# Attention masks written by matmuls of 64 rows by 64 columns instead of 128 by 128

**Profiler page.** One profiled execution on the slowest core, in us unless ns is written; L12 is line 12 of the kernel. 1 busy time (PEld: TensorE's weight loads), 2 busy tenths in 40 slices (PEclk: granted clock), 3 DMA queues, 4 the chain that ended last, 5 costly groups with the idle time before them and its releaser, 6 DMA issues. The chain is left out here.

```text
span 613.0 us, 15717 instructions
## 1 busy us (share of the span) xinstructions
PE 510.4 (83%) x4582; PEld 384.4 (63%) x4583; DVE 423.2 (69%) x1147; ACT 313.0 (51%) x667; POOL 303.0 (49%) x511
## 2 busy tenths in 40 slices
PE   3473899999999999998888757979999999999910
PEld 2242566666666666665554425669999999999910
DVE  5253578888888888888541536668878887888815
ACT  2103466666666666665445514516666666666610
POOL 5423244776777776766353271523444443434445
PEclk9558899999999999999676896979999999999975
DMA  8119111222222222222010029501212112121147
GB/s 236 57 59 340 50 57 63 76 70 79 69 69 70 76 81 76 70 81 74 29 34 23 10 60 408 155 22 39 59 51 60 55 53 59 47 63 55 38 152 259
DMA packets 43235, 53.35 MB, mean 87 GB/s; under 512 B 7489, under 2 KB 35206, under 8 KB 42800
## 3 DMA queue, kind: packets, MB, share of 16 engines
q1 hardware_dynamic: 32992, 36.24, 18.3%
q0 software_dynamic: 4960, 13.82, 6.9%
q10 hardware_dynamic: 5232, 2.63, 1.5%
HBM read 26.04 MB, written 12.14 MB: 62 GB/s over the span
## 5 line engine op out<-in xcount | busy, mean ns | idle before, releaser
L615 ACT ACTIVATE prob<-st 128x768 f32<-128x768 f32 x128 | 103.9, 811 | 111.9 <-PE st L1136 109.0
L779 DVE TENSOR_REDUCE m<-mx 128x6 f32<-128x768 f32 x128 | 122.1, 954 | 53.3 <-PE mx L1132 48.6
L574 POOL DMA_INDIRECT ydram<-yo,xr x75 | 74.1, 988 | 107.4 <-ACT yo L736 104.5
L1125 PE MATMUL st<-qk 26*128 26x256 f32 (+1 forms) x512 | 59.7, 308 | 27.9 <-ACT prob L615 9.3
L1125 PEld LDWEIGHTS st<-qk 26*128 26x128 f32 x512 | 42.5, 194 | 58.6 <-issue 25.6
L1129 PE MATMUL mx<-qk 24*128 24x128 f32 (+1 forms) x512 | 67.5, 343 | 10.0 <-DMA qk<-hl 5.2
L477 POOL DMA_INDIRECT routed<-pay,pos_i x64 | 65.2, 1018 | 17.0 <-issue 16.0
L725 ACT ACTIVATE gl<-fgl 128x384 f32<-128x384 f32 x75 | 39.4, 525 | 51.3 <-DVE fgl L1048 51.3
L1369 PE MATMUL pv<-we,actT 128*128 x450 | 62.4, 275 | 1.2 <-ACT actT L729 1.2
L1369 PEld LDWEIGHTS pv<-we,actT 128*128 128x128 f32 x450 | 60.6, 191 | 1.7 <-issue 1.7
L1154 PE MATMUL pv<-prob,vaug 128*18 128x256 f32 (+1 forms) x1024 | 58.6, 350 | 0.0
(11 more groups left out here) (165 smaller groups left out, 1191.8 us busy)
## 6 DMA issues: line engine op xcount, KB each, us to landing
qk<-hl SPq DMA_DIRECT2D x192, 64.0 KB
xr<-routed SPq DMA_DIRECT2D x77, 65.0 KB, 1.8
we<-in_we POOLq DMA_DIRECT2D x1, 4608.0 KB, 17.0
be_row<-in_be SPq DMA_DIRECT2D x1, 4608.0 KB, 20.1
be_row<-ydram SPq DMA_DIRECT2D x16, 256.0 KB, 5.2
we<-in_we SPq DMA_DIRECT2D x1, 2304.0 KB, 8.5
x2T_all<-x2T SPq DMA_DIRECT2D x16, 128.0 KB, 2.0
out<-be_row ACTq DMA_DIRECT2D x8, 256.0 KB, 3.9
```

The lines of the kernel that those rows point to most:

```text
L574: gp.indirect_dma_start(out=ydram, out_offset=bass.IndirectOffsetOnAxis(ap=xr[:, k, D:D + 1].bitcast(U32), axis=0), in_=yo[:, k, :], in_of ...
L615: sc.activation(prob[:, c % 4], st[:, :, 0:PCOLS], ACT.Exp).then_inc(sem("exp"), 1)
L779: ve.tensor_reduce(m3[:, c // 4, first:first + 2, :], mx[:, :, 0:3 * P].rearrange("p b (k c) -> p b k c", k=3), AX.X, ALU.max, negate=True ...
L1125: mm(st[:, jj, cols], qk[rows, p, g, 1, keys], qk[rows, p, g, 0, kb * P:S], start=(kb == 0), stop=False)
```

**Old kernel.**

- time, median of 3 runs: 614.95 us
- profiled execution, its own time: 614.79 us
- span of its profile: 613.0 us
- TensorE busy: 510.4 us, 83%
- VectorE busy: 423.2 us, 69%
- ScalarE busy: 313.0 us, 51%
- GpSimd busy: 303.0 us, 49%
- mean granted TensorE clock: 0.905
- mask matmuls on mx (L1132), 256 of them: 53.1 us busy, 291 ns each
- mask matmuls on st (L1136), 256 of them: 51.5 us busy, 285 ns each
- stretch 80 to 370 us, attention alone: TensorE busy 259.59 us, VectorE 210.48, ScalarE 166.21, clock 0.94

**Task.**

```python
scores = jnp.einsum('bhqd,bhkd->bhqk', q, k) / jnp.sqrt(jnp.float32(D_K))
causal = jnp.tril(jnp.ones((S, S), dtype=bool))
scores = jnp.where(causal, scores, -jnp.inf)
attn = _my_softmax(scores, axis=-1)          # max, exp, sum over keys
ctx = jnp.einsum('bhqk,bhkd->bhqd', attn, v)
...
x = x + attention(layernorm(x))
x = x + experts(layernorm(x))
```

**Modification.** Each 128 by 128 mask matmul becomes two: one for each half of the output partitions, each contracting over 64 rows only. The mask constant is laid out anew, so that both halves of it lie on the partitions 0 to 63 and again on 64 to 127. The scores' masks use the half of the rows that the chunk's score matmuls use (pair), the maxima's masks the other half (1 - pair).

```diff
+HALF_P = P // 2
...
-        mask_b = asb("mask_b", [P, 2, 2, P], BF16)
+        mask_b = asb("mask_b", [P, 4, 2, P], BF16)
...
+                def masks(banks, pair, kind):
+
+                    rows = slice(pair * HALF_P, (pair + 1) * HALF_P)
+                    for jj in range(2):
+                        for b in range(2):
+                            out = banks[b * HALF_P:(b + 1) * HALF_P, jj, :]
+                            i = mm(corners(out), ident_b[rows, rows], mask_b[rows, kind * 2 + b], start=False, stop=True)
+                    return i
+
...
                     if top:
-                        for jj in range(2):
-                            i = mm(corners(mx[:, jj, :]), ident_b[:], mask_b[:, 1], start=False, stop=True)
-                        i.then_inc(sem("max"), 1)
+                        masks(mx, 1 - pair, 1).then_inc(sem("max"), 1)
                     if core:
-                        for jj in range(2):
-                            i = mm(corners(st[:, jj, :]), ident_b[:], mask_b[:, 0], start=False, stop=True)
-                        i.then_inc(sem("st"), 1)
+                        masks(st, pair, 0).then_inc(sem("st"), 1)
...
+def by_halves(m):
+
+    return np.tile(m.reshape(2, HALF_P, P).transpose(1, 0, 2).reshape(HALF_P, 2 * P), (2, 1))
...
-        "mask": np.concatenate([later, later.T], 1),
+        "mask": np.concatenate([by_halves(later), by_halves(later.T)], 1),
```

More of the change, by code:

```diff
@@ L170, in build @@
         raw = prob[:].rearrange("p a h c -> p (a h c)")
-        mask_raw, tri_raw = raw[:, 0:2 * P], raw[:, 2 * P:3 * P]
+        mask_raw, tri_raw = raw[:, 0:4 * P], raw[:, 4 * P:5 * P]
         ctxT = asb("ctxT", [P, 2, S])
@@ L952, in step @@
                     ve.tensor_copy(ident_b[:], ident[:])
-                    ve.tensor_copy(mask_b[:], mask_raw.rearrange("p (a c) -> p a c", a=2).unsqueeze(2).to_broadcast([P, 2, 2, P]))
+                    ve.tensor_copy(mask_b[:], mask_raw.rearrange("p (a c) -> p a c", a=4).unsqueeze(2).to_broadcast([P, 4, 2, P]))
                     ve.tensor_copy(tri_b[:], tri_raw[:]).then_inc(sem("cast_done"), 1)
@@ L1419, in constants @@
     return {
-        "ident": np.eye(P, dtype=f), "rope": rope, "mask": np.concatenate([later, later.T], 1),
+        "ident": np.eye(P, dtype=f), "rope": rope, "mask": np.concatenate([by_halves(later), by_halves(later.T)], 1),
         "tri": (r[:, None] < r[None, :]).astype(f), "iota_e": np.tile(np.arange(E, dtype=f), (P, 1)),
```

**Forecast.** Attention's 128-chunk loop was taken as the bound, closed by exp with VectorE 0.07 us behind. Saving 0.07 us less 0.03 for instructions gives 0.04 a chunk, about 5 us: 615 to 610 us, range 600 to 619.

**Outcome.** Change in run time: +1.3%.

The changed kernel took 622.92 us (median of 4 runs, 617.05 to 625.74) against 613.79 us for the kernel before (4 runs), a ratio of 1.0127 with a 95% interval of 1.0075 to 1.0179. A second set of runs on another occasion gave 621.99 us and a ratio of 1.0137 (1.0060 to 1.0215).

What follows compares the result with a forecast made beforehand.

Steps and rivals of the forecast that it cites:

- column halves and row halves run side by side: Attention masks on TensorE: two column halves of one bank, and two row halves, were claimed to overlap.
- the scores' masks end 0.1 us earlier: Attention chunk: scores' masks start after about 0.11 us instead of 0.23, so they end some 0.1 us earlier.
- the maxima's masks take the same time: Attention chunk, masks ahead of VectorE's maximum: if the halves overlap, they still take about 0.23 us.
- 0.07 us a chunk counts until VectorE closes the loop: Attention loop: exp closes it, VectorE 0.07 us behind, so only 0.07 of the 0.1 us saved counts there.
- twice as many instructions cost 0.03 us a chunk: Mask matmuls in each attention chunk: handling twice as many instructions was estimated to cost 0.03 us a chunk.
- The sum of 0.04 us a chunk, 5 us in all: Net saving claimed over attention's 128 chunks: 0.04 us each, about 5 us, from 615 to about 610 us.
- The way to slower that was named: Maxima's masks' column halves run serially, 0.45 us not 0.23: 19 us more, 634 us; slower by over 1%: chance 0.20.

**Why the prediction was wrong.**

The main cause of the slowdown is TensorE's clock: with the masks on quarters of the array (64 by 64) it stays at 1.2 GHz for longer at the start and at the end of attention. The change took 622.92 us against 613.79. In one profile of the changed kernel (626.53 us) the granted clock is 0.50 throughout from 30 to 75 us and from 300 to 340 us; in the kernel before it rises between 45 and 50 us and is partly up in the later stretch. That profile loses 5.9 us in the first two steps of attention and 4.2 in the last two (a step is the work between the first exps of two sequences). In a second profile of it, its fastest execution (617.05 us), the low level lasted until between 65 and 70 us and attention ended no later than before.

The place of the loss was tested: with the quarter masks in pipeline steps 3 to 12 alone the ratio was 0.996 (0.989 to 1.003), with them only outside those steps 1.010 (1.003 to 1.017); by the medians over all executions 1.002 and 1.007. The profiles agree with the clock as the reason. In all three with full masks at the start (the kernel before, the one with full masks cut by columns, the one with quarter masks in the middle) the granted clock first rose between 45 and 50 us. In the five with quarter masks there it didn't rise before 65 us (in one of them by the durations of its matmuls). The first two and last two steps together took 81.2, 80.0 and 74.9 us in the first three, and 82.0, 91.3 and 87.8 us in the three that have quarter masks there on both tensors. They differ as much within a group as between the groups, so one profile alone proves little.

The times of single executions point the same way; here is the mean granted clock beside the time, for the change and for the kernel with quarter masks at both ends, all ten executions in which the clock reads below 0.92:

| granted clock | 0.867 | 0.869 | 0.870 | 0.876 | 0.884 | 0.884 | 0.889 | 0.891 | 0.893 | 0.899 |
|---|---|---|---|---|---|---|---|---|---|---|
| us | 626.01 | 626.53 | 625.74 | 626.11 | 621.99 | 620.10 | 618.85 | 617.05 | 618.52 | 617.57 |

From 0.899 to 0.867 is 0.032 x 2 x 620 = 40 us more at half rate, for 8.4 us more time. That is in line with a chunk with little other work, 2.5 us at the low clock (49.36 to 51.87 us in one profile of the change) and 2.0 at the high one (49.42 to 51.39 before): 40 us are 16 chunks of 2.5, so 8 us. At the same clock the kernel before is no faster: at 0.891, 0.899, 0.899 and 0.901 it took 622.45, 618.01, 619.50 and 619.00 us. But it is there more seldom: 6 of its 30 executions beside the experiments read 0.903 or less, 10 of these 14. The four other executions, with a reading above 0.92 (620.49 to 625.37 us), don't fit; one of them was profiled, and its records lack the low stretch at the start, which the durations of its matmuls show. The Trainium skill, "TensorE: Matmul & The Clock Gate", section Seeing it yourself, warns that the trace's clock events have been seen to be unreliable; this run agrees, with 1.00 recorded beside durations of the low clock.

A small part of the loss isn't a longer low level. In the last step only the scores' masks are left, with nothing to run beside them, and the clock is low in both kernels. The next other work then begins 0.56 us after the first mask instead of 0.40 (310.61 to 311.17; 323.55 to 323.95 before), and the first six distances between the step's exps add up to 17.0 us instead of 16.3.

What of the small masks keeps the clock low stays open. It is not the number of instructions: full masks cut in two by columns, with as many instructions, took 614.58 us, a ratio of 1.0001. It is not the larger constants, since the kernel with quarter masks in the middle alone has still larger ones and lost nothing. Whether it is the smaller part of the array at work, or the gap of 0.2 us between quarter and full arrays, wasn't separated. The number of such gaps doesn't put the kernels in order: with the maxima's masks alone cut there is one in a chunk, as in the whole change, and the low level lasted until between 105 and 120 us; with the scores' masks alone cut there are two, and it lasted until about 91.

Point by point:

- **That column halves and row halves run side by side, and the scores' masks end 0.1 us earlier.** Right, and a little better: exp started 0.50 us after the first mask instead of 0.65, and the next work on TensorE 0.35 us after it instead of 0.45. By the records the scores' first masks even started ahead of the maxima's second ones.
- **That the maxima's masks take the same time.** Right: VectorE started 0.44 us after the first mask, 0.43 before.
- **That 0.07 us a chunk counts until VectorE closes the loop.** Misread. VectorE ended 0.07 us before exp, but the next chunk started 0.15 us after VectorE's end and only 0.08 after exp's (307.64, 307.71 and 307.79 in the chunk that the prediction read): the two tied. The prediction took the ends and left out the way from each end to the next start. TensorE's waits for VectorE between 107 and 292 us went from 2.5 to 8.5 us, as the next two fences show.
- **That twice as many instructions cost 0.03 us a chunk.** No run shows such a cost. It would be 3.8 us in 128 chunks, a ratio of 1.006; full masks cut in two by columns, with as many instructions, had 1.0001 (0.9952 to 1.0049).
- **The sum of 0.04 us a chunk, 5 us in all.** In steps 2 to 13, 96 chunks at full clock, the change gave 1.7 us against the one profile of the kernel before, 0.02 us a chunk instead of 0.04.
- **The step that failed:** the sum priced each chunk at one clock and carried it to all 128. It had no term for what the change does to the clock itself, though the page before shows it low at both ends of attention. In the slower profile of the change that term, against the change, was most of the 10.1 us lost in the first two and last two steps; the 1.7 us gained between them are small beside it. By the medians the whole came to 6.9 and 9.1 us slower in the two sets of runs.
- **The way to slower that was named**, column halves one after the other for 634 us, didn't happen. The time was outside the range of 600 to 619 us.

Waits of TensorE for the two engines between 107 and 292 us (waiter <- engine, total us, times, longest), of the kernel before:

```profile
PE st L1125 <- ACT prob L615: 4.4, 13, 0.9
...
PE st L1125 <- DVE m L779: 2.5, 11, 0.2
```

and of the changed kernel:

```profile
PE st L1135 <- DVE m L780: 8.5, 24, 1.1
PE st L1135 <- ACT prob L616: 3.3, 7, 0.7
```

**What to carry to other kernels.**

Where a loop's matmuls are made shorter or smaller, look at the granted clock of each stage first: a saving of hundredths of a microsecond a chunk at full clock is lost if the low clock then lasts 20 us longer. If TensorE goes to quarter arrays, let pieces on different rows and columns go together, and don't put full-array work between them. With both kinds of masks cut, the next work began 0.35 us after the first mask, against 0.45 with full masks; with one kind alone it was 0.57 or 0.66, and the kernel with the scores' masks alone cut was 5% slower. And compare two engines that close a loop by when the next start follows each one's end, not by their ends.

**What the runs showed of the hardware.**

- Masks of 64 by 64 run side by side on four quarters of the array: eight of 256 columns started within 0.14 us and let the next work begin 0.35 us after the first, where four full ones needed 0.45. At the low clock it was 0.58 instead of 0.83 us (46.77 to 47.35, and 45.53 to 46.36 before).
- With masks on one tensor alone, as in the step ahead of the first exp, the quarter arrays lose: the next projection began 0.57 us after the first mask (43.47 to 44.04), 0.40 before (42.56 to 42.96), both at the low clock.
- Between a 64 by 64 mask and 128 by 128 work, either way, TensorE's weight loads paused for 0.20 to 0.21 us at full clock.
- By the records, matmuls on different rows of the array do not always start in program order: the scores' first masks at 304.76 us came ahead of the maxima's second ones at 304.88, which are issued before them.
- The granted clock in the records can be wrong for a whole stretch: 1.00 was recorded from 20 us on where the matmuls had the durations of 1.2 GHz.
